# Attention with a shift row: the row laid out by DMA from the row maxima, and one max instruction over two banks of products

## The edit

- The maxima are kept as `[128, 4]`, query 4p+j in partition p, column j. For this the rough scores take every fourth query as a block: the weights of block j are the columns j, j+4, j+8, ... of `q_hh`.
- The row is laid out by one DMA from `negmax` to row 0 of `q_ml`. The two identity products and the two copies are gone.
- The two banks of `M` are one tile of two banks, and one max instruction reads both (128x1024, result 128x2). The four rough products run as two pairs; each pair waits for the maximum of the pair before.
- The fourth rough product, that ran alone after `scores(1)`, now stands beside the third ahead of it.
- SyncE issues the `k_1h` layouts in the next even step, behind the shift row, and not in the odd step.

```diff
--- before.py
+++ after.py
@@ -95,7 +95,7 @@
         k_1h = [sb(f"k_1h{i}", [P, T], fp32r) for i in range(4)]
 
 
-        negmax = [sb(f"negmax{i}", [P, 2, 33], fp32r) for i in range(2)]
+        negmax = [sb(f"negmax{i}", [P, NT], fp32r) for i in range(2)]
         probs = [sb(f"probs{i}", [P, 2 * T]) for i in range(2)]
         p_hi = [sb(f"p_hi{i}", [P, NT, T], fp32r) for i in range(2)]
         p_lo = [sb(f"p_lo{i}", [P, NT, T], fp32r) for i in range(2)]
...
@@ -141,7 +140,8 @@
 
 
         SC = [bank("SC0", 2), bank("SC1", 2)]
-        M = [bank("M0"), bank("M1")]
+        Mboth = bank("M", 2)
+        M = [Mboth[:, 0:512], Mboth[:, 512:1024]]
         OUT = [bank("OUT0"), bank("OUT1")]
         SCbank = [SC[n // 2][:, (n % 2) * 512:(n % 2) * 512 + 512] for n in range(4)]
         WT = [OUT[1], OUT[0], M[0], M[1]]
@@ -228,9 +228,8 @@
         lo_ok = sem("lo_ok")
         m_made = sem("m_made")
         max_ok = sem("max_ok")
-        shift_made = sem("shift_made")
-        shift_ok = sem("shift_ok")
-        shift_rest_ok = sem("shift_rest_ok")
+        shift_in = [sem(f"shift_in{i}") for i in range(2)]
+        half_made = sem("half_made")
         scores_made = sem("scores_made")
         p_hi_ok = sem("p_hi_ok")
         p_lo_ok = sem("p_lo_ok")
@@ -344,8 +343,21 @@
             def lay_out_keys_again(s, half, made):
                 sp.dma_start(k_1h[s.slot][R:P, :].bitcast(fp32), hi_part(made)[halves[half], :].bitcast(fp32)).then_inc(k_1h_in[s.slot], 16)
 
+            def lay_out_shift(s):
+                sp.wait_ge(max_ok, s.n * 2 + 2)
+                if not s.at_least(4):
+                    sp.wait_ge(pad_ok, 8)
+                sp.dma_start(q_ml[s.slot][0:1, :].rearrange("o (p j) -> o p j", j=NT).bitcast(fp32),
+                             negmax[s.par][:, :].bitcast(fp32)).then_inc(shift_in[s.par], 16)
+
             def one(quad, k):
                 s, a3, a4, a6 = Step(quad, k), Step(quad, k + 3), Step(quad, k + 4), Step(quad, k + 6)
+                s1 = Step(quad, k + 1)
+                if s1.real():
+                    lay_out_shift(s1)
+                if k % 2 == 0 and Step(quad, k - 1).real() and a3.real():
+                    lay_out_keys_again(Step(quad, k + 2), 0, a3)
+                    lay_out_keys_again(a3, 1, a3)
                 if a4.real():
 
                     if k == -4:
@@ -374,8 +386,6 @@
                         sp.wait_ge(lo_ok, a4.n + 1)
                         lay_out_keys(a3, 0, a4)
                         lay_out_keys(a4, 1, a4)
-                        lay_out_keys_again(a3, 0, a4)
-                        lay_out_keys_again(a4, 1, a4)
                     else:
                         sp.wait_ge(lo_ok, a4.n + 1)
                         lay_out_keys(a3, 0, a4)
...
@@ -513,7 +523,7 @@
             def load_tokens(b):
                 for half in range(2):
                     if b > 0 and half == 0:
-                        pool.wait_ge(shift_made, b * H + 2)
+                        pool.wait_ge(half_made, b * H)
                     elif b > 0:
                         pool.wait_ge(o_made, b * H)
                     tiles = slice(half * 2, half * 2 + 2)
@@ -647,7 +657,7 @@
 
             def one(quad, k):
                 s = Step(quad, k)
-                s2, s1, a4 = Step(quad, k - 2), Step(quad, k + 1), Step(quad, k + 4)
+                s2, a4 = Step(quad, k - 2), Step(quad, k + 4)
 
                 def normalise(half):
 
@@ -691,11 +701,6 @@
                 if s.real():
                     exponentials(1)
                     high_part(1)
-                if s1.real():
-                    act.wait_ge(shift_made, s1.n + 1)
-                    if not s1.at_least(4):
-                        act.wait_ge(pad_ok, 14)
-                    act.activation(q_ml[s1.slot][0:1, 0:T // 2], M[1][0:1, 0:T // 2], ACT.Copy).then_inc(shift_ok, 1)
                 if a4.real():
                     act.wait_ge(proj_made, a4.n + 1)
                     laid_out(act, quad, k, *([(k_hl_in, 32), (k_1h_in, 16)] if k % 2 else [(q_hh_in, 32)]))
@@ -804,22 +809,18 @@
             for b in range(2, B):
                 last = statistics(b)
             link(last)
-            dve.wait_ge(const_ok, 1)
-            dve.tensor_copy(ident_r[:, :], ident[:, :]).then_inc(const_ok, 1)
 
             def one(quad, k):
                 s = Step(quad, k)
                 s2, s1, a4 = Step(quad, k - 2), Step(quad, k + 1), Step(quad, k + 4)
 
-                def maxima(tiles):
-                    for j in tiles:
-                        dve.wait_ge(m_made, s1.n * NT + j + 1)
-                        if j == 0 and not s1.at_least(2):
-                            dve.wait_ge(pad_ok, 10)
-                        elif j == 0:
-                            dve.wait_ge(shift_made, s1.n - 1)
-                        dve.tensor_reduce(negmax[s1.par][:, j % 2, j // 2 * 32:j // 2 * 32 + 1], M[j % 2][:, :], AX.X, ALU.max,
-                                          negate=True).then_inc(max_ok, 1)
+                def maxima(half):
+                    dve.wait_ge(m_made, s1.n * 2 + half + 1)
+                    if half == 0 and s1.at_least(2):
+
+                        dve.wait_ge(shift_in[s1.par], (s1.quad * 2 + s1.slot // 2) * 16)
+                    dve.tensor_reduce(negmax[s1.par][:, half * 2:half * 2 + 2], Mboth[:, :].rearrange("p (j t) -> p j t", j=2),
+                                      AX.X, ALU.max, negate=True).then_inc(max_ok, 1)
 
                 def low_part(half):
                     dve.wait_ge(p_hi_ok, s.n * 2 + half + 1)
@@ -838,20 +839,14 @@
                                    OUT[j][:, 0:2 * (D + 1)].rearrange("p (n e) -> p n e", n=2)[:, :, D:D + 1]).then_inc(rden_ok, 1)
 
                 if s1.real():
-                    maxima(range(0, 2))
+                    maxima(0)
                 if s2.real():
                     reciprocals(0)
                     reciprocals(1)
                 if s1.real():
-                    maxima(range(2, NT))
+                    maxima(1)
                 if s.real():
                     low_part(0)
-                if s1.real():
-
-                    dve.wait_ge(shift_made, s1.n + 1)
-                    if not s1.at_least(4):
-                        dve.wait_ge(pad_ok, 14)
-                    dve.tensor_copy(q_ml[s1.slot][0:1, T // 2:T], M[1][32:33, 0:T // 2]).then_inc(shift_rest_ok, 1)
                 if s2.real():
 
                     dve.wait_ge(y_ok, s2.n * 2 + 2)
...
@@ -993,24 +988,21 @@
                 s2, before, s1 = Step(quad, k - 2), Step(quad, k - 1), Step(quad, k + 1)
                 a3, a4 = Step(quad, k + 3), Step(quad, k + 4)
 
-                def maxima(tiles):
-
-                    for j in tiles:
-                        if j == 0:
-                            pe.wait_ge(q_hh_in[s1.slot], (s1.quad + 1) * 32)
-                            pe.wait_ge(k_hl_in[s1.slot], (s1.quad + 1) * 32)
-                            if s.real():
-                                pe.wait_ge(max_ok, s.n * NT + NT - 1)
-                            else:
-                                pe.wait_ge(w_ok, 4)
-                        elif j == 1:
-                            if s1.at_least(1):
-                                pe.wait_ge(shift_ok, s1.n)
-                                pe.wait_ge(shift_rest_ok, s1.n)
+                def maxima(half):
+
+                    if half == 0:
+                        pe.wait_ge(q_hh_in[s1.slot], (s1.quad + 1) * 32)
+                        pe.wait_ge(k_hl_in[s1.slot], (s1.quad + 1) * 32)
+                        if s.real():
+                            pe.wait_ge(max_ok, s.n * 2 + 2)
                         else:
-                            pe.wait_ge(max_ok, s1.n * NT + j - 1)
-                        pe.matmul(M[j % 2][:, :], q_hh[s1.slot][:, j * P:(j + 1) * P], k_hl[s1.slot][:, :],
-                                  start=True, stop=True).then_inc(m_made, 1)
+                            pe.wait_ge(w_ok, 4)
+                    else:
+                        pe.wait_ge(max_ok, s1.n * 2 + 1)
+                    for j in range(half * 2, half * 2 + 2):
+                        last = pe.matmul(M[j % 2], q_hh[s1.slot][:, :].rearrange("d (p j) -> d p j", j=NT)[:, :, j],
+                                         k_hl[s1.slot][:, :], start=True, stop=True)
+                    last.then_inc(m_made, 1)
 
                 def scores(half):
 
@@ -1039,16 +1031,14 @@
                         pe.matmul(o, xa_cur[:, 0, u, :], p_hi[before.par][:, u, :], start=u == 0, stop=False)
                         pe.matmul(o, xa_cur[:, 1, u, :], p_hi[before.par][:, u, :], start=False, stop=False)
                         last = pe.matmul(o, xa_cur[:, 0, u, :], p_lo[before.par][:, u, :], start=False, stop=u == NT - 1)
-                    if half == 1:
-                        last.then_inc(o_made, 1)
+                    last.then_inc(o_made if half == 1 else half_made, 1)
 
                 if s1.real():
```

(30 more changed lines are left out.)

## The computation

```python
xn = _layernorm(x)                                      # x: 4 x 512 x 128
xq = jnp.einsum('btd,hrd->bthr', xn, Q)                 # Q, K: 16 x 64 x 128
xk = jnp.einsum('bud,hrd->buhr', xn, K)
scores = jnp.einsum('bthr,buhr->bthu', xq, xk) / sqrt(128)
attn = jax.nn.softmax(scores, axis=3)
att = jnp.einsum('bthu,bud,hde->bte', attn, xn, VO)     # VO: 16 x 128 x 128
x = x + att + experts(xn)                               # all fp32
```

## The kernel as it stood

| | before |
|---|---|
| median of 3 runs | 558.54 us (557.8 to 561.0) |
| the profiled execution's own time | 558.25 us |
| its span | 556.4 us |
| granted TensorE clock, mean over the span | 0.984 |
| TensorE matmul busy | 529.7 us (95%) |
| VectorE busy | 473.7 us (85%) |
| ScalarE busy | 411.3 us (74%) |
| mean busy share of the 16 DMA engines from 250 to 350 us | 0.57 |
| chain that ended last | PE 92%, DVE 3%, DMA 2% |
| one max instruction of VectorE (L821, 128x512) | x256, mean 685 ns |
| weight load of the rough scores (L1012) | x256, mean 192 ns |

### Its profile

One profiled execution on the slowest core, in us unless ns is written; L12 is line 12 of the kernel. 1 busy time (PEld: TensorE's weight loads), 2 busy tenths in 40 slices (PEclk: granted clock), 3 DMA queues, 4 the chain that ended last, 5 costly groups with the idle time before them and its releaser, 6 DMA issues.

```text
span 556.4 us, 10988 instructions
## 1 busy us (share of the span) xinstructions
PE 529.7 (95%) x2761; PEld 438.3 (79%) x2761; DVE 473.7 (85%) x830; ACT 411.3 (74%) x746; POOL 95.2 (17%) x114
## 2 busy tenths in 40 slices
PE   3389999999999999999999999999999999999996
PEld 3277888878988888888888888888888888888884
DVE  6677999996647999999999999999999999999983
ACT  2556888882216888888888888888888888888885
POOL 6243873002214833000000020000000110000000
PEclk9688999999999999999999999999999999999999
DMA  9967865564554665555555565555555655555600
GB/s 247 202 172 193 201 167 142 127 146 109 150 151 120 170 176 123 132 132 132 132 120 122 121 158 120 122 132 132 132 129 120 163 122 123 121 122 132 155 17 19
DMA packets 63861, 76.59 MB, mean 138 GB/s; under 512 B 8896, under 2 KB 36576, under 8 KB 63840
## 3 DMA queue, kind: packets, MB, share of 16 engines
q1 hardware_dynamic: 59584, 70.05, 53.4%
q0 software_dynamic: 1664, 4.20, 2.4%
q10 hardware_dynamic: 2592, 2.10, 1.5%
HBM read 11.29 MB, written 4.72 MB: 29 GB/s over the span
## 4 chain that ended last, share of the span: by engine, by line
PE 92%; DVE 3%; DMA 2%; ACTq 1%; issue 1%; ACT 1%; SPq 0%
PE M L1012 11%; PE SC L1025 11%; PE OUT L1040 11%; PE OUT L1039 11%; PE SC L1026 10%; PE OUT L1041 10%; PE OUT L1069 10%; PE OUT L1100 3%; PE OUT L1101 3%; PE OUT L1102 3%; PE OUT L1166 2%; PE M L1166 2%; PE M L1085 1%; DMA k_hl<-lo_made 1%; PE SC L1155 1%; PE SC L1157 1%
## 5 line engine op out<-in xcount | busy, mean ns | idle before, releaser
L821 DVE TENSOR_REDUCE negmax<-M 128x1 fp32r<-128x512 f32 x256 | 170.2, 685 | 37.4 <-PE M L1012 33.8
L666 ACT ACTIVATE probs<-SC 128x1024 f32<-128x1024 f32 x128 | 133.5, 1043 | 69.8 <-PE SC L1026 69.8
L830 DVE TENSOR_TENSOR p_lo<-probs,p_hi 128x1024 fp32r<-128x1024 f32 x128 | 155.2, 1213 | 2.0 <-ACT p_hi L675 1.9
L675 ACT ACTIVATE p_hi<-SC 128x1024 fp32r<-128x1024 f32 x128 | 134.1, 1048 | 0.0
L1012 PE MATMUL M<-k_hl,q_hh 128*128 128x512 f32 x256 | 98.3, 426 | 9.4 <-DMA k_hl<-lo_made 7.6
L1025 PE MATMUL SC<-q_hh,k_hl 128*128 128x512 f32 x256 | 101.6, 397 | 0.0
L1026 PE MATMUL SC<-q_ml,k_1h 128*128 128x512 f32 x256 | 101.3, 396 | 0.0
L1040 PE MATMUL OUT<-p_hi,xa_cur 128*128 128x512 f32 x252 | 100.1, 397 | 0.0
L1039 PE MATMUL OUT<-p_hi,xa_cur 128*128 128x512 f32 x252 | 99.7, 396 | 0.0
L1041 PE MATMUL OUT<-p_lo,xa_cur 128*128 128x512 f32 x252 | 99.4, 394 | 0.0
L659 ACT ACTIVATE y_sb<-OUT,rden 128x128 f32<-128x128 f32 x256 | 80.5, 375 | 2.7 <-DVE rden L837 2.5
(11 more groups left out here) (169 smaller groups left out, 590.0 us busy)
## 6 DMA issues: line engine op xcount, KB each, us to landing
q_hh<-hi_made SPq DMA_DIRECT2D x124, 128.0 KB, 2.3
k_hl<-hi_made SPq DMA_DIRECT2D x62, 128.0 KB, 2.2
k_hl<-lo_made SPq DMA_DIRECT2D x62, 128.0 KB, 2.4
q_ml<-lo_made SPq DMA_DIRECT2D x62, 128.0 KB, 2.4
k_1h<-hi_made SPq DMA_DIRECT2D x62, 128.0 KB, 2.4
w_cur<-W SPq DMA_DIRECT2D x60, 128.0 KB, 2.0
w_cur<-in_L_ffn_w SPq DMA_DIRECT2D x16, 256.0 KB, 3.0
xa_cur<-xa POOLq DMA_DIRECT2D x8, 256.0 KB, 2.6
```

The costliest lines, as they stand in the source:

```text
L666: act.activation(probs[half][:, :], SC[half][:, :], ACT.Exp, scale=SCALE)
L675: act.activation(p_hi[s.par][:, half * 2:half * 2 + 2, :].rearrange("p n t -> p (n t)"), SC[half][:, :], ACT.Exp, scale=SCALE).then_inc(p_ ...
L821: dve.tensor_reduce(negmax[s1.par][:, j % 2, j // 2 * 32:j // 2 * 32 + 1], M[j % 2][:, :], AX.X, ALU.max, negate=True).then_inc(max_ok, 1)
L830: dve.tensor_tensor(lo, probs[half][:, :], hi.bitcast(fp32), ALU.subtract).then_inc(p_lo_ok, 1)
```

## On the chip

Change in run time: +1.9%.

| | before | after |
|---|---|---|
| median | 558.40 us (557.8 to 561.0) | 569.23 us (567.37 to 572.14) |
| ratio, with 95% interval | | 1.0193 [1.0146, 1.0240] |
| profiled execution, span | 558.25, 556.4 us | 569.57, 567.6 us |
| mean granted TensorE clock | 0.984 | 0.977 |

A forecast was written before the change was run, and what follows sets the result against it. TensorE was taken to bound the kernel: 558.5 us, less 11.5 for the identity products, plus 3 for waiting on the joint maximum and 2 for the exposed shift row, gave 552 us, between 545 and 563.

The forecast's parts named there:

- TensorE sets the time: Where the change acts, the chain of waits is TensorE's own work without a gap, 7.34 us a head step, 64 steps.
- The identity products cost 0.18 us a step: In TensorE's chain, removing the two identity products saves 0.18 us a step, 11.5 us at most over 64 steps.
- One maximum over both banks costs 0 to 0.1 us a step: The second pair of rough products waits for one max instruction reading both tiles: 0 to 0.1 us a step, 3 us in all.
- the sum: Whole kernel: 558.5 - 11.5 + 3 + 2 = 552 us.
- The weight load with every fourth column: Rival at the maxima's weight loads: at twice 0.19 us, each of 256 outlasts its product by 0.15 us, +38 us; 12%.
- The shift row's DMA is exposed once or twice for 2 us: The row's DMA fits in the loops with 0.6 us spare; exposed at the start and around the experts stage, about 2 us.

## Afterwards

### Why the prediction was wrong

The prediction was 552 us, faster; the kernel took 569.23 us for 558.40, slower by 1.9%. The main cause: the row of maxima, which TensorE needs in every step, was put on the DMA queue, and five loads of the expert stage stood in front of it. The kernel is a pipeline of 64 steps, one for each head. At head 3 of the kernel after, the row's DMA ended 7.85 us after its issue where it has about 3.5 us to be in time (in an undisturbed step it is issued at 307.77 and read at 311.38), TensorE was idle for 5.0 us and was granted a clock of 0.52 from 60 to 64 us; the steps of heads 2 and 3 together took 21.7 us for 14.7. Of 12.1 us of such stalls 10.5 lie in steps where TensorE waited for this row, 1.6 where VectorE waited for GpSimd. The other half of the cause is that the saving that should have paid for it, 0.17 us in each of the 64 steps, was lost in the same step to a slower weight load and to the pairing of the maxima: an undisturbed step took 7.323 us for 7.319.

- **TensorE sets the time: right.** The chain of the kernel before is TensorE's at 92%, and in the undisturbed steps the changes of TensorE's own work showed in the length of the step. In the kernel after, its share is 82%: in the steps of heads 2, 10 and 14 the chain leaves TensorE for SyncE's queue and the row's DMA.
- **The identity products cost 0.18 us a step: right.** With the stride and the pairing undone and GpSimd's work and the loads rearranged, the steps took 7.150 us for 7.319: 0.169 us, 10.8 us over 64 steps. That kernel took 547.33 us for 558.28; that this is 11 us too is in part luck, as 4.2 us of new stalls stood against a start 4.7 us shorter in its profiled execution.
- **One maximum over both banks costs 0 to 0.1 us a step: at the upper bound, with a wrong picture.** With neighbouring columns and the pairing left, the steps took in turn 7.15 and 7.35 us, so 0.10 us in the mean, some 6 us over 64 steps where the sum had 3. The wait comes whole in every second step: there the weights of the pair were loaded from 303.18 us, after a maximum that ended at 303.13, when the weight loads of the output products had been through since 303.09.
- **The weight load with every fourth column costs nothing in the sum, and only as a rival (12%), at twice its length, 38 us: wrong, and the step that failed in the undisturbed steps.** The prediction compared all four loads of a step with a product of 0.23 us ahead of them. Three have such a product, and behind it even a load of 0.31 us cost nothing in the chain. The fourth stands behind eight output products that start 0.11 us apart, and they don't hide it. The load grew from 188 to 309 ns; put alone into the kernel before, it made that product 0.35 us long in place of 0.23, each step 0.145 us longer, and the kernel 571.74 us for 558.61 (4.4 us of these 13 are a wait of VectorE at head 3, below). Beside the pairing it costs less (7.323 us for 7.25), since the two waits fall on the same product. The Trainium skill (SBUF — State Buffer, "Door 1: The DMA port swizzle (why `[64,N]` ≈ `[32,N]`)") says that SBUF has lines of 16 bytes and that an access to a new line pays a penalty. With that the trace agrees: neighbouring fp32 columns took 188 ns, columns 16 bytes apart 309 ns. The same note counts a stride of up to 4 fp32 as free; for this load a stride of 4 was not, and the measurement decides. Strides of 2 and 3 were not run.
- **The shift row's DMA is exposed once or twice for 2 us: mis-sized, the step that failed most.** The estimate took 3 us, 0.6 us to issue and a median of 2.4 us to land, and the median says nothing of a burst. At heads 2 and 3 it cost 7.0 us, with the DMA engines full; at heads 10 and 11 2.7 us, as the row was issued 2.8 us after it was ready, behind five loads that SyncE was still issuing; at head 14 0.8 us. The trace before had the sign: SyncE issued the five loads from 54.30 to 56.86 us, and the DMA engines were at a share of 1.08 from 60 to 64 us. With the row put ahead of the loads and GpSimd's work cut, the next head's row came 6.70 us after its issue; with the loads spread over five steps as well the stall was gone (7.38 us for the step of head 3).
- **What VectorE's free time would let in wasn't asked.** VectorE now pauses 0.3 to 0.5 us ahead of a subtraction. At head 3 GpSimd's instruction of 3.46 us had started in that pause and the subtraction took 4.23 us, not 1.22; at heads 34 and 50 an addition of 1.29 us did the same and cost 0.8 us each. With GpSimd's work cut in pieces of 128x128 those two steps fell from 8.10 to 7.34 us. The Trainium skill (SBUF — State Buffer, "SBUF: two separate sides") says that the two engines share a port pair as an exclusive lock, held for a whole instruction by whoever starts first, where VectorE's instruction has two inputs in SBUF and GpSimd's reads SBUF. The trace agrees in both directions: the same conversion of GpSimd took 2.10 us before the change, to the end of VectorE's subtraction, and 0.54 us in the kernel after.

How the 11 us close: with the row ahead of the loads, the loads spread and GpSimd's work cut, and stride and pairing left as changed, the kernel took 559.22 us for 558.28 (ratio 1.0019, interval 0.9999 to 1.0039). So about 10 us of the loss were stalls at a few heads, and the rest of the change was worth nothing. In the trace after, the row's DMA alone is on the chain at head 3, and VectorE's wait runs beside it. Either is enough for a long step: with only the strided load put into the kernel before, which has no such DMA, VectorE's wait made the step 11.88 us; with GpSimd's work cut and the row ahead of the loads, the row's DMA made it 10.87 us; with the loads spread as well it was 7.38 us. The spread loads with GpSimd's work whole were not run.

### What to carry to other kernels

A transfer put into the chain of each step is priced not by its median but by the busiest stretch it passes: list the bursts on its queue, and ask at each whether the row would still be in time. In these traces a weight load is hidden by the product just ahead of it, so a longer load is checked against the shortest such product, not the usual one. And when two changes cost at the same place, undoing one shows only part of its price; undo them one after the other until the step has the length of its products.

### What the runs showed of the hardware

- A weight load of 128x128 fp32r took 309 ns with columns 16 bytes apart and 188 ns with neighbouring ones. Behind a product of 0.23 us it cost nothing in the chain, behind products that start 0.11 us apart it cost 0.12 us.
- VectorE's two-input instruction from SBUF (1.22 us) took 4.23 us beside a GpSimd instruction of 3.46 us that had started 0.3 us sooner, and 1.24 us among twelve GpSimd pieces. GpSimd paid for the cut: 7.04 us for the twelve, two of which waited beside VectorE's subtractions, and 3.46 for the one.
- The DMA of 128 pieces of 16 bytes cost TensorE no wait in most steps (in the fastest kernel a median of 1.9 us from issue to landing, 3.8 us at most); behind five loads, with the DMA engines at a share of 1.0, it ended 7.85 us after its issue.
- TensorE was idle from 57.9 to 62.9 us; its granted clock was 0.52 from 60 to 64 us, and score products took 0.43 us each in place of 0.23.
